# Linear attention layer: work on K ahead of work on Q, decays computed in the previous group's chunk loop, Z projected last

## The chip, the cores and the metric

The kernel runs on one core of one Trainium2 chip, as one program. The metric is device time in microseconds (us), from the median of several runs. The engines named below are TensorE (PE, with its weight loads PEld), VectorE (DVE), ScalarE (ACT), GpSimd (POOL) and SyncE (SP), which issues the DMAs. Each engine takes its instructions in the order in which they are written; semaphores order the engines against each other.

## The reference, cut to what matters

The program computes two transformer layers; the change is in the attention of the second one, a gated delta rule over 16 heads, two batches of 1024 tokens each and a width of 256:

```python
qkv = silu(causal_conv4(x @ Wqkv));  q, k, v = split(qkv);  z = x @ Wz
q, k = l2norm(q), l2norm(k)
def step(M, inp):                      # one token, every head
    M = M * exp(g_t)
    Mk = einsum('bhd,bhdv->bhv', k_t, M)
    M = M + einsum('bhd,bhv->bhdv', k_t, (v_t - Mk) * b_t)
    return M, einsum('bhd,bhdv->bhv', q_t, M)
out = out * rsqrt(mean(out**2) + EPS) * norm_w * silu(z);   return out @ Wout
```

## The kernel before

`attention1_heads` goes through 8 **groups** (`RUNS`): four heads of one batch each, `r // 2` choosing the heads and `r % 2` the batch. A group works chunk by chunk on 8 chunks of 128 tokens. Inside a chunk the recurrence is a triangular system per head, so a group has a front, in which everything that doesn't depend on the state is made for all chunks, and a chunk loop, in which the state is carried on.

The front in its order before: K's four heads are projected (`project`, L1570), the fourth tap of the convolution is taken by ACT (`last_tap`, L1806) and the other three by DVE (`conv`, L2036, three instructions a head). Between the heads PE makes two chunks of decays at a time (`decays`, L1589 and L1590; ACT's `exp_decays`, L1810). Then come Q's four heads, the sums of squares of K and Q by matmuls against a column of ones (`sums`, L1597), the gains (`k_gains`, L2046 to L2051), and, chunk by chunk, the products of K with K and with Q in one 128x256 matmul (`products`, L1604). POOL scales the decays by the gains ahead of that (L1992) and Q's columns by another decay behind it (L2001); DVE multiplies products and decays (`mask`, L2063 for K with K, L2065 for K with Q). The K-with-K blocks go to DRAM and back in another layout (SP, L1526 and L1528), and 32 by 32 triangles are inverted in place, the columns from 22 on by DVE (`invert`, L2077 and L2081), those ahead by POOL (L2010, L2014). The inverse goes back through DRAM (L1531, L1535) and is turned by DVE (`turn_blocks`, L2088). Around the inversion V is projected, convolved, turned (`turn_v`, L1612) and stored with a scale (`store_v`, L1831), and Z is projected (`project_z`, L1581) and stored (`store_z`, L1838). The pieces of the inverse are then joined (`level5`, `level6`, L1625 to L1653).

The chunk loop has, on PE, `state_k` (L1669), `state_q` (L1678), `solve` (L1687), `state_u` (L1696), `att_u` (L1703), `turn_k` (L1662), `turn_out` (L1710), the two levels for the next chunk, and `project_out` (L1719); `add_out` on DVE (L2144) ends a chunk.

What sets the order is the order of writing, and a list of PSUM buffers: the jobs of the front take the pairs of banks `h_pair0` to `h_pair2` in turn (`JOBS`, `PAIRS = 3`), and a job waits until the job three places ahead of it in the list has been read (`fill`, `wait_read`).

Of the kernel before, what the change touches and what calls it, by code (L numbers as in the profile page):

```python
# [24 lines left out]
P = 128  # L25
D = 256
# [1343 lines left out]
class Heads:  # L1370


    def __init__(self, nc, ctx):
# [38 lines left out]
        self.ps_tk = by_head(half[2])  # L1412
        self.ps_out = half[3][:, 0:D]
# [7 lines left out]
JOBS = [("K", 0), ("D", 0), ("K", 1), ("D", 1), ("K", 2), ("D", 2), ("K", 3), ("D", 3), ("Q", 0), ("Q", 1), ("Q", 2), ("Q", 3),  # L1421
        *[("A", ch) for ch in range(TB)],
        ("V", 0), ("V", 1), ("Z", 0), ("VT", 0), ("Z", 1), ("VT", 1), ("V", 2), ("V", 3), ("Z", 2), ("VT", 2), ("Z", 3), ("VT", 3)]
PAIRS = 3
MINUS_GAIN, ROOT, EPS_Q = range(3)


def attention1_heads(nc, core, t, gates, taps, into_dram):

    with ExitStack() as ctx:  # L1430
# [26 lines left out]
        COLUMN = {K_: KEY, Q_: 0, V_: 2 * KEY}  # L1457
        S_STEPS = 1 + (TB - 1) * 2

        def job(r, kind, i):  # L1460

            n = JOBS.index((kind, i))
            return n % PAIRS, r * len(range(n % PAIRS, len(JOBS), PAIRS)) + n // PAIRS + 1

# [28 lines left out]
        with nc.Block() as blk_:  # L1493
            @blk_.sync
            def _(sp):
# [8 lines left out]
                for r in range(RUNS):  # L1504
                    q, b = r // B, r % B
                    if r:
                        sp.wait_ge(added, r * TB)
                    sp.dma_start(h_.de[:, :, 1, :], into_dram[r].partition_broadcast(P)).then_inc(into_in, 16)
                    if b == 0:
                        sp.dma_start(h_.wo[:, :, :], Wout[:, q * QH:(q + 1) * QH, :]).then_inc(wo_in, 16)  # L1510
# [9 lines left out]
                    for part in range(2):  # L1520
                        sp.wait_ge(vp_ready, r * TB + part * 4 + 4)
# [18 lines left out]
            def _(pe):  # L1540
                pe.wait_ge(const_pool, 3)

                def wait_read(r, kind, i):

                    if kind in ("K", "Q", "V"):
                        pe.wait_ge(conv_ready, conv_units(r, kind, i))
                    elif kind == "D":
                        pe.wait_ge(dec_ready, r * (TB // 2) + i + 1)
                    elif kind == "A":
                        pe.wait_ge(att_ready, r * TB + i + 1)  # L1550
                    elif kind == "Z":
                        pe.wait_ge(z_stored, r * QH + i + 1)
                    else:
                        pe.wait_ge(v_stored, r * QH + i + 1)

                def fill(r, kind, i):
                    n, count = job(r, kind, i)
                    before = JOBS.index((kind, i)) - PAIRS
                    if before >= 0:
                        wait_read(r, *JOBS[before])  # L1560
                    return h_.pair[n], filled[n]

                def project(r, kind, h):
# [8 lines left out]
                    mm.then_inc(done, 1)  # L1572

                def project_z(r, i):
# [8 lines left out]
                    mm.then_inc(done, 1)  # L1583

                def decays(r, i):
                    to, done = fill(r, "D", i)
                    for k in range(2):
                        pe.wait_ge(trig_ready, r * TB + 2 * i + k + 1)
                        pe.matmul(to[:, k * 512:k * 512 + 512], core.tri[:, 0, :], flat(h_.trig[k]), start=True, stop=False)  # L1589
                        mm = pe.matmul(to[:, k * 512:k * 512 + 512], core.identb[:, :],  # L1590
                                       h_.below[:, :].unsqueeze(1).broadcast_to([P, QH, P]), start=False, stop=True)
                    mm.then_inc(done, 1)
# [7 lines left out]
                def products(r, ch):  # L1600
                    pe.wait_ge(q_silu, (r + 1) * QH)
                    to, done = fill(r, "A", ch)
                    for h in HS:
                        mm = pe.matmul(to[:, h * 256:h * 256 + 256], h_.kq[:, 0, h, chunk(ch)], h_.kq[:, :, h, chunk(ch)],  # L1604
                                       start=True, stop=True)
# [51 lines left out]
                def turn_k(r, ch):  # L1657
                    n = r * TB + ch
                    if ch:
                        pe.wait_ge(kd_ready, n)  # L1660
                    for h in HS:
# [61 lines left out]
                project(0, "K", 0)  # L1723
                for r in range(RUNS):
                    q, b = r // B, r % B
                    if r:
                        pe.wait_ge(added, r * TB)
                    decays(r, 0)
                    for h in range(1, QH):
                        project(r, "K", h)  # L1730
                        decays(r, h)
                    for h in range(3):
                        project(r, "Q", h)
                    for h in HS:
                        sums(r, h, k_sq, k_sum, h_.ps_sum[0])
# [3 lines left out]
                    for ch in range(TB):  # L1739
                        products(r, ch)  # L1740
                        if ch in (1, 3):
                            sums(r, 2 + ch // 2, q_sq, q_sum, h_.ps_sum[1])
                    project(r, "V", 0)
                    project(r, "V", 1)
                    project_z(r, 0)
                    turn_v(r, 0)
                    project_z(r, 1)
                    turn_v(r, 1)
                    project(r, "V", 2)
                    project(r, "V", 3)  # L1750
                    project_z(r, 2)
                    turn_v(r, 2)
                    project_z(r, 3)
                    turn_v(r, 3)
                    for kind, i in JOBS[-PAIRS:]:
# [3 lines left out]
                    level5_turned(r, 0)  # L1759
                    turn_k(r, 0)  # L1760
                    level5(r, 0)
                    level6_turned(r, 0)
# [3 lines left out]
                    for ch in range(TB):  # L1766
# [17 lines left out]
                        if ch:  # L1784
                            project_out(r, ch - 1)
# [1274 lines left out]
```

## Time and profile before

| | us |
|---|---|
| median of 3 runs (3498.44 to 3504.98) | 3500.49 |
| the profiled execution's own time | 3498.31 |
| its span, first to last instruction | 3496.3 |

| engine | busy us | share of the span |
|---|---|---|
| PE | 2735.9 | 78% |
| DVE | 1626.4 | 47% |
| ACT | 1135.0 | 32% |
| POOL | 881.7 | 25% |

The eight groups take 1776 us of the span, from 1184 to 2960, in nearly equal parts of about 222 us. The shares are means over stages that have different limits, so a part of a group is read from its own stretch of the trace: the stage windows give the length, the busy time of each engine and the granted clock of a stretch; the timeline gives each instruction with its start, its length, and in brackets how long its engine sat idle ahead of it and what ended that.

### The profile page before, as it was taken

Reading aid. Unit: us, or ns where it says so; the run is one execution under the profiler, and the core shown is the slowest. Engines: PE = TensorE matmul, PEld = TensorE weight load, DVE = VectorE, ACT = ScalarE, POOL = GpSimd, SP = SyncE. Lnnn points to the kernel's source line nnn. Section 1 sums busy time; section 2 is a strip of 40 time slices with the busy share of each in tenths; the row PEclk is TensorE's granted clock in tenths of the full one; section 3 lists DMA queues with packets and bytes.
Section 4 is the critical chain, followed back from the end, with each engine's and each line's share of the span. In section 5 each row is a group of like instructions: output and inputs, shape, how many; then the busy total and the mean of one; then the engine's idle time right before and its main releaser. Section 6 shows DMA issues by size and latency. Waiting matters only on the chain. (4 is left out here: it accounts for less than half of the span.)

```text
span 3496.3 us, 47512 instructions
## 1 busy us (share of the span) xinstructions
PE 2735.9 (78%) x15721; PEld 1823.3 (52%) x15722; DVE 1626.4 (47%) x3794; ACT 1135.0 (32%) x2785; POOL 881.7 (25%) x1139
## 2 busy tenths in 40 slices
PE   5276887651982879979889798897988978989986
PEld 3132333430652548656576565765757657655543
DVE  3397001562326364565645646446464464313336
ACT  3000664110001333334333343343333433653331
POOL 0300000055333140311403114032140321354430
PEclk9576998565555689989899898898988989999998
DMA  3996000021544110110101101011000010553322
GB/s 99 124 243 134 0 0 27 0 61 12 140 113 144 56 25 1 49 25 31 24 2 40 34 31 25 2 39 34 31 13 13 25 25 25 156 171 93 94 72 86
DMA packets 287132, 202.53 MB, mean 58 GB/s; under 512 B 126120, under 2 KB 256706, under 8 KB 286936
## 3 DMA queue, kind: packets, MB, share of 16 engines
q1 hardware_dynamic: 269338, 170.46, 18.9%
q0 software_dynamic: 14336, 23.26, 2.0%
q10 hardware_dynamic: 3264, 6.29, 1.6%
q8 instruction: 114, 1.87, 0.2%
q14 instruction: 80, 0.65, 0.1%
HBM read 129.34 MB, written 86.71 MB: 62 GB/s over the span
## 5 line engine op out<-in xcount | busy, mean ns | idle before, releaser
L1570 PE MATMUL h_pair<-xT,h_w 128*128 128x512 f32 x768 | 359.9, 620 | 12.6 <-DMA h_w<-in_L_attn_Wqkv 12.6
L2036 DVE SCALAR_TENSOR_TENSOR h_kq<-h_pair,l_taps,h_kq 128x1021 f32<-128x1021 f32 (+2 forms) x192 | 245.2, 1281 | 102.7 <-ACT h_kq L1806 98.2
L2020 POOL TENSOR_TENSOR h_temp<-h_temp,h_rms 128x512 f32<-128x512 f32 x64 | 66.5, 1039 | 886.3 <-ACT h_rms L1888 849.5
L1570 PEld LDWEIGHTS h_pair<-xT,h_w 128*128 128x128 f32 x768 | 152.3, 201 | 190.0 <-issue 184.5
L1597 PEld LDWEIGHTS h_pair<-ones,h_temp 128*128 128x128 f32 x1024 | 149.2, 233 | 28.5 <-ACT h_temp L1825 23.8
L1597 PE MATMUL h_pair<-ones,h_temp 128*128 128x1 f32 x1024 | 147.4, 278 | 17.2 <-ACT h_temp L1825 17.2
L1581 PE MATMUL h_pair<-h_w,xT 128*128 128x512 f32 x256 | 132.9, 667 | 16.0 <-DVE h_temp L2036 16.0
L482 PE MATMUL a_sc<-a_qs,a_ks 99*128 x384 | 105.4, 347 | 43.8 <-ACT x_tok L534 17.7
L1719 PE MATMUL h_pair<-h_wo,h_temp 128*128 128x256 f32 x512 | 129.4, 396 | 11.0 <-ACT h_temp L1895 11.0
L1604 PE MATMUL h_pair<-h_kq 128*128 128x256 f32 x512 | 137.7, 433 | 0.0
L2108 DVE SCALAR_TENSOR_TENSOR h_temp<-h_temp,l_gates,h_pair 128x128 f32<-128x128 f32 x224 | 62.8, 342 | 157.1 <-PE h_pair L1696 157.1
L2036 DVE SCALAR_TENSOR_TENSOR h_temp<-h_pair,l_taps,h_temp 128x1021 f32<-128x1021 f32 (+2 forms) x96 | 121.5, 1280 | 27.8 <-ACT h_temp L1806 25.6
L2731 POOL DMA_INDIRECT m_y<-x_yo,x_dest x96 | 97.3, 1014 | 146.5 <-ACT x_yo L2802 128.9
L1604 PEld LDWEIGHTS h_pair<-h_kq 128*128 128x128 f32 x512 | 110.7, 221 | 18.2
L1612 PE MATMUL h_pair<-ident,h_temp 128*128 128x128 f32 x256 | 40.6, 311 | 99.2 <-ACT h_temp L1815 99.2
L460 PE MATMUL a_sc<-a_ks,a_qs 96*128 x192 | 56.9, 387 | 72.3 <-DMA a_ks<-qk_parts 64.5
L1806 ACT ACTIVATE h_kq<-h_pair,l_taps 128x1024 f32<-128x1024 f32 x64 | 70.8, 1106 | 131.2 <-PE h_pair L1570 131.2
L570 DVE COPY a_ot<-a_o 128x1024 f32<-128x1024 f32 x8 | 9.8, 1224 | 222.0 <-PE a_o L492 222.0
L442 POOL COPY a_v_stat<-v_aug 128x544 f32 x8 | 5.3, 666 | 424.9 <-PE a_o L492 423.8
L1992 POOL TENSOR_TENSOR h_vx<-h_de,h_sc 128x512 f32<-128x512 f32 x64 | 64.2, 1039 | 188.8 <-issue 165.7
L1868 ACT ACTIVATE h_temp<-h_pair,h_sc 128x128 f32<-128x128 f32 x256 | 73.8, 367 | 115.9 <-PE h_pair L1687 115.8
L927 POOL DMA_INDIRECT m_x<-r_ext,r_out_rows x96 | 96.9, 1009 | 51.4 <-issue 29.0
(467 smaller groups left out, 6407.6 us busy)
## 6 DMA issues: line engine op xcount, KB each, us to landing
h_de<-l_into SPq DMA_DIRECT2D x8, 2048.0 KB, 7.6
m_x<-a_zero SPq DMA_DIRECT2D x1, 13824.0 KB
x_xg<-m_x SPq DMA_DIRECT2D x48, 288.0 KB, 2.9
m_y<-a_zero SPq DMA_DIRECT2D x1, 12288.0 KB
c_rows<-m_y SPq DMA_DIRECT2D x16, 768.0 KB, 4.4
o_rows<-m_y SPq DMA_DIRECT2D x16, 512.0 KB, 4.4
qk_parts<-a_parts SPq DMA_DIRECT2D x16, 384.0 KB, 3.5
a_qs<-qk_parts SPq DMA_DIRECT2D x12, 512.0 KB, 53.8
```

The source lines that it names most:

```text
L482: pe.matmul(sc[r][:, a:e], ks[0:AROWS, bh, s * P:(s + 1) * P], qs[0:AROWS, bh, s * P + a:s * P + e], start=True, stop=(a > 0), skip_group_ ...
L927: pool.indirect_dma_start(xbuf, bass.IndirectOffsetOnAxis(ap=out_rows[:, tile, k:k + 1], axis=0), ext[:, tile, :], None, bounds_check=SLOT ...
L1570: mm = pe.matmul(to[:, a:a + 512], h_.w[:, ty, c, h * DK:(h + 1) * DK], core.xT[:, c, b * T + a:b * T + a + 512], start=(c == 0), stop=(c ...
L1581: mm = pe.matmul(to[:, k * 512:k * 512 + 512], core.xT[:, c, at:at + P], h_.w[:, Z_, c, :], start=(c == 0), stop=(c == KC - 1))
L1597: mm = pe.matmul(ps[:, ch, h:h + 1], h_.sq[h % 2][:, chunk(ch)], core.ones[:, 0:1], start=True, stop=True)
L1604: mm = pe.matmul(to[:, h * 256:h * 256 + 256], h_.kq[:, 0, h, chunk(ch)], h_.kq[:, :, h, chunk(ch)], start=True, stop=True)
L1719: mm = pe.matmul(h_.ps_out, h_.ot[:, h, :], h_.wo[:, h, :], start=(h == 0), stop=(h == QH - 1), skip_group_check=True)
L1806: act.activation(store(kind, h), src[:, :], ACT.Copy, scale=tap(r, TYPE[kind], h, CONV - 1)).then_inc(tapped, 1)
L1868: step = act.activation(h_.u[:, h, :], h_.ps_u[g][:, u, :], ACT.Copy, scale=own(ch, MINUS_GAIN, h))
L2020: pool.tensor_tensor(h_.og, h_.og, spread(h_.rms[:, :], [P, QH, P]), ALU.mult).then_inc(og_ready, 1)
L2036: step = v.scalar_tensor_tensor(out=to[:, d:T], in0=h_.pair[n][:, 0:T - d], scalar=tap(r, ty, h, k), in1=to[:, d:T], op0=ALU.mult, op1=ALU ...
L2731: pool.indirect_dma_start(ybuf, bass.IndirectOffsetOnAxis(ap=dest[:, 2 * i + g:2 * i + g + 1], axis=0), yo[i % Y1_BUFS][:, g, :], None, bo ...
```

## The change

Every group still makes the same values. Moved are these parts:

- **Decays.** Those of the next group are made one chunk at a time in this group's chunk loop, behind `project_out` (PE), at the end of ACT's iteration (`exp_decays`, now one chunk) and ahead of the output's scale on POOL (`decay_rows`). Their PSUM is the bank of `turn_k`. The first group makes all eight in its front.
- **K first.** K's heads 0 to 2 of the next group are projected at the end of this group; the sums of K's squares are put between the matmuls of Q's heads 0 and 1. `products` is split: K with K for two chunks at a time (KK), ahead of Q's heads 2 and 3; K with Q (KQ) later. `mask` is split into `mask_k` and `mask_q`, which take two chunks an instruction.
- **Inversion.** On DVE it stands behind Q's convolutions and ahead of V's; on POOL ahead of the scaling of Q.
- **V and Z.** V's heads are turned and projected in alternation, Z comes last, and the first levels of chunk 0 stand between Z's jobs.
- **PSUM.** Four pairs of banks, and each job's pair is given by a table.

```diff
-PAIRS = 3
+PAIR_OF = {("K", 0): 0, ("K", 1): 3, ("K", 2): 2, ("K", 3): 0, ("Q", 0): 1, ("Q", 1): 2,
...
+PAIRS = 4
@@ SP
                     if r:
-                        sp.wait_ge(added, r * TB)
+                        sp.wait_ge(gated, r * TB)
                     sp.dma_start(h_.de[:, :, 1, :], into_dram[r].partition_broadcast(P)).then_inc(into_in, 16)
...
                     refill(("K", "Q"))
                     for part in range(2):
-                        sp.wait_ge(vp_ready, r * TB + part * 4 + 4)
+                        sp.wait_ge(vp_ready, r * NPAIR + part * 2 + 2)
@@ PE
+                def decays(r, ch):
+                    n = r * TB + ch
+                    to = h_.ps_dec[0 if r else 1 + ch % 2]
+                    pe.wait_ge(trig_ready, n + 1)
...
+                def products(r, kind, i):
+                    pe.wait_ge(k_silu if kind == "KK" else q_silu, (r + 1) * QH)
+                    to, done = fill(r, kind, i)
+                    for k in range(2):
+                        for h in HS:
+                            mm = pe.matmul(to[:, k * 512 + h * P:k * 512 + h * P + P], h_.kq[:, 0, h, chunk(2 * i + k)],
+                                           h_.kq[:, 0 if kind == "KK" else 1, h, chunk(2 * i + k)], start=True, stop=True)
                     mm.then_inc(done, 1)
...
                         if ch:
                             project_out(r, ch - 1)
+                        if ch and r + 1 < RUNS:
+                            decays(r + 1, ch - 1)
                     if r + 1 < RUNS:
                         project(r + 1, "K", 0)
                     turn_out(r, TB - 1)
+                    if r + 1 < RUNS:
+                        decays(r + 1, TB - 1)
                     project_out(r, TB - 1)
+                    if r + 1 < RUNS:
+                        project(r + 1, "K", 1)
+                        project(r + 1, "K", 2)
@@ POOL
                         pool.tensor_tensor(h_.xs[:, 0:m, m:SPLIT], h_.xs[:, 0:m, m:SPLIT], tmp, ALU.add).then_inc(inv_pool, 1)
                         inverse += 1
+                    pool.tensor_tensor(h_.sc[:, ROOT, :, :].rearrange("p c h -> p (c h)"), h_.sk[:, :, :].rearrange("p c h -> p (c h)"),
+                                       h_.phalf[:, 0:1].broadcast_to([P, SYS]), ALU.pow).then_inc(root_ready, 1)
+                    pool.wait_ge(into_in, (r + 1) * 16)
+                    for ch in range(TB):
+                        pair, count = job(r, "KQ", ch // 2)
+                        pool.wait_ge(filled[pair], count)
...
@@ DVE
                     conv(r, "Q", 0)
+                    k_gains(r)
                     conv(r, "Q", 1)
-                    k_gains(r)
+                    for i in range(NPAIR):
+                        mask_k(r, i)
                     conv(r, "Q", 2)
                     conv(r, "Q", 3)
-                    for ch in range(TB):
-                        mask(r, ch)
-                    q_eps(r)
+                    invert(r)
                     conv(r, "V", 0)
                     conv(r, "V", 1)
-                    invert(r)
+                    for i in range(NPAIR):
+                        mask_q(r, i)
+                    q_eps(r)
                     conv(r, "V", 2)
+                    turn_blocks(r)
                     conv(r, "V", 3)
+                    add_x01(r, 0)
```

PE, group 3, from Q's third head to V's first two, before (`h_pair` with its number is the PSUM pair that is written, `h_kq` holds K and Q, `h_w` the weights):

```order
L1570 MATMUL h_pair1<-xT,h_w 128x512 x4
L1597 MATMUL h_pair3<-ones,h_temp 128x1 x32
L1570 MATMUL h_pair2<-xT,h_w 128x512 x4
L1597 MATMUL h_pair3<-ones,h_temp 128x1 x16
L1604 MATMUL h_pair0<-h_kq 128x256 x4
L1604 MATMUL h_pair1<-h_kq 128x256 x4
L1597 MATMUL h_pair3<-ones,h_temp 128x1 x8
...
L1570 MATMUL h_pair2<-xT,h_w 128x512 x4
L1570 MATMUL h_pair0<-xT,h_w 128x512 x4
```

The same engine in a later group now, from the last matmul of Q's second head to the start of V's first head:

```order
L1579 MATMUL h_pair2<-xT,h_w 128x512
L1619 MATMUL h_pair3<-ones,h_temp 128x1 x4
L1647 MATMUL h_pair0<-h_kq 128x128 x8
L1647 MATMUL h_pair1<-h_kq 128x128 x8
L1647 MATMUL h_pair0<-h_kq 128x128 x8
L1647 MATMUL h_pair1<-h_kq 128x128 x8
L1579 MATMUL h_pair2<-xT,h_w 128x512 x4
L1579 MATMUL h_pair0<-xT,h_w 128x512 x4
L1639 MATMUL h_pair3<-ones,h_temp 128x1 x16
L1647 MATMUL h_pair1<-h_kq 128x128 x8
L1579 MATMUL h_pair2<-xT,h_w 128x512
```

The four KK jobs (L1647) now stand ahead of Q's heads 2 and 3 (L1579); two of them write a pair that the job two places ahead has filled, so they wait for `mask_k`.

ACT from V's third head to the last store of Z, before (`h_temp` holds V, `h_v` its stored form, `h_de` the gate from Z):

```order
L1806 ACTIVATE h_temp<-h_pair2,l1_taps 128x1024
L1806 ACTIVATE h_temp<-h_pair0,l1_taps 128x1024
L1815 ACTIVATE h_temp<-h_temp 128x1024
L1838 ACTIVATE h_de<-h_pair1 128x2x512
L1831 ACTIVATE h_v<-h_pair2,h_sc 128x128 x8
L1815 ACTIVATE h_temp<-h_temp 128x1024
L1838 ACTIVATE h_de<-h_pair0 128x2x512
L1831 ACTIVATE h_v<-h_pair1,h_sc 128x128 x8
```

The same place now:

```order
L1862 ACTIVATE h_temp<-h_pair2,l1_taps 128x1024
L1886 ACTIVATE h_v<-h_pair0,h_sc 128x128 x8
L1862 ACTIVATE h_temp<-h_pair1,l1_taps 128x1024
L1886 ACTIVATE h_v<-h_pair0,h_sc 128x128 x8
L1870 ACTIVATE h_temp<-h_temp 128x1024
L1892 ACTIVATE h_de<-h_pair0 128x2x512
L1900 ACTIVATE h_temp<-h_pair3 128x128
L1886 ACTIVATE h_v<-h_pair2,h_sc 128x128 x8
L1905 ACTIVATE h_xt<-h_pair3 32x4x32
```

`store_v` of heads 0 and 1 (L1886, from `h_pair0`) now stands behind the tap of heads 2 and 3 (L1862), and both turned heads use the same pair.

## Rows read from the trace of the kernel before

**Rows 1.** The page, its first line.
```profile
span 3496.3 us, 47512 instructions
```
**Rows 2.** Stage windows, group 3: length, busy PE, PEld, DVE, ACT, POOL, clock, DMA.
```profile
1834.17:1933.77 99.60, 93.33 (x369) 61.53 (x367) 52.87 (x62) 38.02 (x51) 38.35 (x41) 0.91 0.14 43
1933.77:1956.08 22.31, 14.88 (x40) 6.82 (x40) 20.21 (x64) 8.43 (x20) 11.47 (x31) 0.89 0.00 0
1956.08:1981.19 25.11, 13.52 (x84) 8.77 (x84) 12.79 (x14) 10.37 (x24) 0.00 (x0) 0.64 0.35 84
1981.19:2055.71 74.52, 70.87 (x773) 64.19 (x773) 33.46 (x102) 27.91 (x123) 6.24 (x6) 0.95 0.01 2
```
**Rows 3.** Timeline, K's heads: start, length, engine, line, shape, count, idle before.
```profile
1857.60 3.60 PE L1570 MATMUL h_pair<-xT,h_w 128*128 128x512 f32 x8
1861.03 1.02 PE L1589 MATMUL h_pair<-h_trig,tri 128*128 128x512 f32 x2
1861.23 1.11 ACT L1806 ACTIVATE h_kq<-h_pair,l_taps 128x1024 f32<-128x1024 f32 x1 [2.41 <-PE h_pair L1570]
1862.38 3.92 DVE L2036 SCALAR_TENSOR_TENSOR h_kq<-h_pair,l_taps,h_kq 128x1021 f32<-128x1021 f32 x3 [1.67 <-ACT h_kq L1806]
1863.18 3.60 PE L1570 MATMUL h_pair<-xT,h_w 128*128 128x512 f32 x8
```
**Rows 4.** Timeline, sums, scaling and masks.
```profile
1890.23 8.02 POOL L1992 TENSOR_TENSOR h_vx<-h_de,h_sc 128x512 f32<-128x512 f32 x8 [23.66 <-issue]
1904.85 0.69 DVE L2063 TENSOR_TENSOR h_vx<-h_pair,h_vx 128x512 f32<-128x512 f32 x1 [4.99 <-PE h_pair L1604]
1904.95 1.28 POOL L2001 TENSOR_TENSOR h_kq<-h_kq,h_de 128x512 f32<-128x512 f32 x1 [1.32 <-PE h_pair L1604]
1898.21 5.42 POOL L1994 TENSOR_TENSOR h_sc<-h_sk,h_phalf 128x32 f32<-128x32 f32 x1
1907.40 1.84 PE L1597 MATMUL h_pair<-ones,h_temp 128*128 128x1 f32 x16
```
**Rows 5.** Way through DRAM: SP's waits in group 3, then the timeline.
```profile
SPq L1499 <- PE h_pair L1570: 44.2, 2, 27.6
1913.56 10.63 SPq L1526 DMA_DIRECT2D h_vs_dram<-h_vx  x8
1929.36 0.24 POOL L2010 TENSOR_TENSOR h_tmp_p<-h_vs,h_xs 128x21 f32<-128x21 f32 x1 [6.51 <-DMA h_vs<-h_vs_dram]
```
**Rows 6.** Lock of DVE and POOL: two timeline rows, then one line's times.
```profile
1934.68 0.45 DVE L2081 TENSOR_TENSOR h_xs<-h_xs,h_tmp_v 128x60 f32<-128x60 f32 x1
1953.68 0.22 DVE L2081 TENSOR_TENSOR h_xs<-h_xs,h_tmp_v 128x60 f32<-128x60 f32 x1
L1173 DVE TENSOR_TENSOR m_base<-m_base,c_half x16: 424/425/1906, 1054.0 to 1105.5; 128x256 f32<-128x256 f32 x16
```
**Rows 7.** Timeline behind the inversion, then a stage window as in Rows 2.
```profile
1961.12 1.97 PE L1612 MATMUL h_pair<-ident,h_temp 128*128 128x128 f32 x8 [12.33 <-ACT h_temp L1815]
1963.85 5.84 PE L1581 MATMUL h_pair<-h_w,xT 128*128 128x512 f32 x8 [0.77 <-DVE h_temp L2036]
1970.65 2.17 ACT L1831 ACTIVATE h_v<-h_pair,h_sc 128x128 f32<-128x128 f32 x8
1951.10:1968.20 17.10, 6.32 (x13) 3.42 (x14) 11.87 (x27) 5.08 (x11) 0.00 (x0) 0.50 0.42 92
```
**Rows 8.** Timeline of the chunk loop and of its end.
```profile
1992.81 1.16 PE L1669 MATMUL h_pair<-h_temp,h_kq 128*128 128x128 f32 x8
2011.41 0.68 PE L1653 MATMUL h_pair<-h_vx,h_temp 64*64 64x64 f32 x8 [0.48 <-ACT h_temp L1859]
2012.02 1.99 PE L1719 MATMUL h_pair<-h_wo,h_temp 128*128 128x256 f32 x8
2013.85 1.05 PE L1669 MATMUL h_pair<-h_temp,h_kq 128*128 128x128 f32 x8
2064.36 3.60 PE L1570 MATMUL h_pair<-xT,h_w 128*128 128x512 f32 x8
```

More of the change, by code:

```diff
@@ L1457, in attention1_heads @@
         COLUMN = {K_: KEY, Q_: 0, V_: 2 * KEY}
+        dec_ps = one("dec_ps")
         S_STEPS = 1 + (TB - 1) * 2
         def job(r, kind, i):
-            n = JOBS.index((kind, i))
-            return n % PAIRS, r * len(range(n % PAIRS, len(JOBS), PAIRS)) + n // PAIRS + 1
+            n = PAIR_OF[kind, i]
+            same = [j for j in JOBS if PAIR_OF[j] == n]
+            return n, r * len(same) + same.index((kind, i)) + 1
         def conv_units(r, kind, h):
@@ L1557, in fill, with project @@
                     n, count = job(r, kind, i)
-                    before = JOBS.index((kind, i)) - PAIRS
-                    if before >= 0:
-                        wait_read(r, *JOBS[before])
+                    same = [j for j in JOBS if PAIR_OF[j] == n]
+                    if same.index((kind, i)):
+                        wait_read(r, *same[same.index((kind, i)) - 1])
                     return h_.pair[n], filled[n]
-                def project(r, kind, h):
+                def project(r, kind, h, beside=None):
                     ty, b = TYPE[kind], r % B
@@ L1582, in project_z @@
                                            start=(c == 0), stop=(c == KC - 1))
[L1583 to L1592, printed above, removed]
+                            if (k, c) == (1, KC - 1):
+                                mm.then_inc(done, 1)
@@ new lines, in k_pair_sums, with part @@
+                def k_pair_sums(r, first):
+                    def part(n):
+                        h = first + n // 2
+                        if n % 2 == 0:
+                            pe.wait_ge(k_sq, r * QH + h + 1)
+                        for ch in range((n % 2) * 4, (n % 2) * 4 + 4):
+                            mm = pe.matmul(h_.ps_sum[0][:, ch, h:h + 1], h_.sq[h % 2][:, chunk(ch)], core.ones[:, 0:1],
+                                           start=True, stop=True)
+                        if n % 2:
+                            mm.then_inc(k_sum, 1)
+                    return part
@@ new lines, in q_head_sums, with part @@
+                def q_head_sums(r, h):
+                    def part(n):
+                        if n == 0:
+                            pe.wait_ge(q_sq, r * QH + h + 1)
+                        for ch in range(n * 2, n * 2 + 2):
+                            mm = pe.matmul(h_.ps_sum[1][:, ch, h:h + 1], h_.sq[h % 2][:, chunk(ch)], core.ones[:, 0:1],
+                                           start=True, stop=True)
+                        if n == 3:
+                            mm.then_inc(q_sum, 1)
+                    return part
@@ L1986, in _ @@
                     pool.memset(flat(h_.xs[:, :, :])[:, 0:BLK * BLK:BLK + 1], 1.0).then_inc(xs_eye, 1)
+                for ch in range(TB):
+                    decay_rows(0, ch)
+                for r in range(RUNS):
+                    clear_xs(r)
                     if r:
```

228 lines of the change are left out of this document (124 added, 104 removed), and 3 rows, old and new, of the table PAIR_OF.

## The prediction, made before the kernel was run

> **What bounds the kernel now.** I read the page first for the length [rows 1], then cut one of the eight equal groups, the fourth (group 3, 221.5 us), into stages at four events [rows 2]; all times below count from the first event, the start of `state_k` of the previous group's last chunk. The front takes 99.60 us with PE busy for 93.33 of them, so PE bounds it. The inversion takes 22.31, DVE busy for 20.21: DVE bounds it. Behind the inversion stand 25.11 us with PE busy for 13.52 at a clock of 0.64 of full: there a chain through ACT, DVE and the DMAs binds, and PE works between its level of 1.2 and that of 2.4 GHz. The loop takes 74.52 with PE busy for 70.87, so it is PE's.
>
> Then the timeline, stage by stage, gives the prices. A head's projection has a pitch of 3.43 (1857.60 to 1861.03) and a pair of decays one of 2.15 (to 1863.18), so 1.07 a chunk; a tap takes ACT 1.11, a convolution DVE 3.92 [rows 3]. `mask` takes DVE 0.69, and one head's sums PE 1.84 (1.70 in a row) [rows 4]. SP waits 27.6 us a group for a projection before it can refill a buffer, and the last K-with-K block leaves for DRAM at 1913.56, 15.8 us before POOL can start its inversion [rows 5]. A DVE instruction of two SBUF inputs takes 0.45 with POOL busy and 0.22 alone; on another line one of 0.42 once took 1.91 [rows 6]. Behind the inversion PE idles 12.33, and its eight turns take 1.97 and Z's head 5.84 instead of 3.60, in a stretch granted half the clock, 0.50 [rows 7]. In the loop a chunk takes 10.52 (two chunks, 1992.81 to 2013.85), with a single idle of 0.48; the first chunk takes 11.62 at the lower clock; `project_out` has a pitch of 1.83, and K's first head starts at 2064.36, 8.65 after zero [rows 8].
>
> **The loop.** PE idles only 0.48 a chunk, so a decay of 1.07 there counts in full: six of them between the two events, +6.4. The first chunk has neither `turn_out` (0.4, my estimate), `project_out` (1.83) nor the idle, and full clock is likely by then, since PE runs densely behind the inversion for longer: 8.15 against 11.62, −3.5. Together 77.5, +3.0 a group; bounds from 0, if the idles and ACT hide them, to +6.4. The last group makes none: −3.5.
>
> **The front.** PE is at 8.65 where K's first head used to start; a decay brings it to 9.72, K0 to 13.15, then `turn_out`, a decay, a wait of 0.5 and `project_out` to 17.0. K1 to K3 at 3.43 end at 27.3. Q0 and Q1, each with two heads' sums at 1.70 [rows 4], end at 41.0. From here PE waits: the chain is now tap and convolution. K1 is tapped at 21.75 and three convolutions end at 33.5; ACT's silu, square and the next tap, 1.05 each as a tap of that shape, end at 36.75; Q0's convolution 40.7, silu and tap 42.85, Q1's convolution 46.8 with `k_gains` inside the gaps. Two-chunk masks, 1.22 each (0.15 fixed and twice 0.54, from 0.69), end at 48.05 and 49.25. KK2 must wait for the first, and PE stands still from 45 to 48.35. KK3 ends and its mask at 53.35; Q2 projects 51.95 to 55.4, Q3 to 58.8; their convolutions, DVE 3.92 each with the tap ahead, end at 64.6. The stop of 3.3 at KK2 can bring PE's clock down as the 12.33 did; it costs 0 to 4, I take 1.8. So the inversion can start at 66.4 against 99.60: **−33.2**. The K-with-K blocks leave at 53.4 and are back 7.2 later (the 15.8 of [rows 5] less the rest of its eight sends, worked from their 10.63), at 60.6, ahead of 66.4.
>
> **The inversion.** POOL's scaling of Q for two pairs (1.28 each, [rows 4]) now falls behind its own columns and beside DVE's last ones, and each holds up DVE as in [rows 6]: +2.2, taken from both less one DVE slot; bounds 0 and +5.2 (two of 1.28 for each of two pairs). 24.5 against 22.31. The power on POOL (5.42, [rows 4]) now ends inside the inversion too. I take nothing for it: a long DVE line under it before was not stretched that I could see, but its upper bound is 5.42, and that is a rival. The Trainium skill (SBUF — State Buffer, Who interferes with whom) says that a DVE instruction with two SBUF inputs contends with a GpSimd instruction that reads SBUF, and that whoever holds the shared ports blocks the other for its whole instruction. The trace agrees for 0.45 against 0.22 and for 1.91 against 0.42; by the rule the power would lock as well, and the rival's 3540 would be the time.
>
> **Behind the inversion.** Before, half of this work lay ahead of the inversion or under it. Now what remains for PE is a chain of jobs that take their PSUM pair from one another. KQ1 waits until V0's convolution (3.92) has read its pair and runs to 7.6 at half the clock (16 matmuls of 0.21, twice the 1.05 for eight of [rows 8]); KQ2 waits for V1's convolution and ends at 11.4; KQ3, `turn_v` of head 0 and V2 reach 18.4. Then ACT takes the tap (1.11) and `store_v` (2.17, [rows 7]) before the one pair for both turned heads is free: PE idles 3.6. `turn_v` 1 (0.9) and V3 (3.43 and 1.7 of lower clock) reach 28.1; 3.6 idle again; Z0 with 1.7 more reaches 36.8. Behind it Z1 to Z3 (10.3), two turns (0.9 each), and the last store, a table load, the two levels and their copies (4.9) end at **53.8 against 25.11, +28.7**. Bounds: 43.8, if the tap and store run under PE and the clock stays; 64, if all of V and Z projects at half clock. The Trainium skill (TensorE: Matmul & The Clock Gate, Why this matters for your kernels) warns of idle gaps between bursts of matmuls, which bring the engine back to its lower level; the trace agrees with the 12.33 of idle followed by 0.50, and by that warning each 3.6 of idle costs the next projection half its pace, which the 1.7 and 1.7 above carry.
>
> **Uneven groups.** SP issues in order: in groups 1, 3 and 5 it refills K's and Q's buffers for the next pair of groups, behind Q3 (about 60.8), ahead of the way through DRAM. Eight refills at about 0.5 and 5.6 of transfer bring the triangles at 70.2, 3.8 late; POOL and DVE then invert at once (+1), and the scaling falls behind the inversion (−2.2): +2.6 each, +7.8. Group 0 still makes eight decays in its front, less what it makes no longer twice: +5.6 (eight at 1.07 less 3 of idle).
>
> **The sum.** Seven later groups at −33.2 + 2.2 + 28.7 = −2.3: −16.1. Seven loops of +3.0 and one of −3.5: +17.5. Group 0's front +5.6, the uneven ones +7.8. Together **+14.8**, on the profiled execution's 3498.3 (span 3496.3 and 2.0 around it): **3513 us**. The median of the runs shown, 3500.5, lies 2.2 higher, inside their spread, and I add nothing for it.
>
> **Rivals.**
> 1. *TensorE keeps its clock.* Without the falls at KK2 (1.8), in KQ1 and KQ2 (1.3 each) and in V3 and Z0 (1.7 each) a group is 7.8 shorter: 8 × 7.8 = 62, **3451**, faster. For it: behind the inversion PE now has projections in a row where it had one, and the front runs at 0.91 with its short waits [rows 2]. Against: that stretch before stands at 0.50 [rows 7], and the waits I count are of that kind. [...]
> 2. *The decays in the loop cost nothing,* as ACT and POOL and not PE set the loop after all: 7 × 6.4 = 45 less, **3468**. For it: ACT and DVE end each chunk's last waits. Against: 0.48 idle in 10.52.
> 3. *The power locks DVE as the scaling does:* 5.42 more in the five groups whose triangles come in time, 27, **3540**. For it: both its operands lie in SBUF like those of [rows 6]. Against: its free width is 32, and nothing that ran beside it was visibly long.
> 4. *V and Z project at half clock throughout:* five of the seven late projections 1.7 more, 8.5 × 8 = 68, **3581**. For it: Z's 5.84. Against: they now follow each other.
>
> **How the numbers follow.** Chances: the forecast 0.45, rivals 1 to 4 0.21, 0.08, 0.14 and 0.12. The forecast's own range is 3490 to 3535 (the front's 1.8 between 0 and 4, and ±1.5 a group in the chain behind). A measurement tells from no change what differs by some 0.2%, so "same" is 3493.5 to 3507.5. Of the forecast's 0.45, 0.07 lie below and 0.13 inside; with rivals 1 and 2 faster is 0.36, same with a hundredth of rival 4 is 0.14, slower 0.50. The range 3450 to 3560 leaves out most of rival 4 and of rival 1's lower half.
>
> **What would show it.** Right: in a middle group the inversion on DVE begins 64 to 68 after `state_k`, in groups 1, 3 and 5 about 70; DVE's inversion takes 24 to 25; from its end to `state_k` of chunk 0 pass 50 to 58, with two idles of PE near 3.6 ended by ACT; a loop chunk takes 11.6. Wrong: a loop chunk near 10.5 (rival 2); a clock over 0.9 behind the inversion (rival 1); an inversion of 29 (rival 3); or a stop of PE that I didn't see, in the front above all, where Q2 and Q3 wait for KK, or at the loop's end, where K1 and K2 need buffers that the refill must have filled.

## The result and the profile after

The changed kernel takes 3487.38 us, the kernel before 3503.81 us in the same comparison: a ratio of 0.9954, 95% interval 0.994 to 0.9969, so 11 to 21 us faster. The forecast was 3513, slower. The profiled executions differ by 10.9 us (3487.4 against 3498.3), at the small end of that interval. The page's first line of the changed kernel answers to [rows 1]:

```profile
span 3485.6 us, 48530 instructions
```

The spans differ by 10.7 us, but the eight groups by more. Their first four matmuls start here, in the kernel before and then now:

```profile
1177.26 3.75 PE L1570 MATMUL h_pair<-xT,h_w 128*128 128x512 f32 x4 [12.63 <-DMA h_w<-in_L_attn_Wqkv]
...
1181.32 3.75 PE L1579 MATMUL h_pair<-xT,h_w 128*128 128x512 f32 x4 [12.68 <-DMA h_w<-in_L_attn_Wqkv]
```

What lies ahead is the same program in every kernel here, and this projection starts at 1175.1 to 1182.3 in their profiles. The 4.1 us that it starts later now lie within that spread and can't be put down to the change. The last `state_k` of the last loop starts at 2930.41 instead of 2943.18, 12.8 earlier: the groups themselves are 16.8 us shorter, close to the 16.4 between the medians. Another 2.1 go to the stages behind the loops, which the change doesn't touch either and which last 552 to 557 us.

Stage windows of the changed kernel, cut at the events of [rows 2] (length, busy PE, PEld, DVE, ACT, POOL, clock, DMA share, GB/s). First group 4, whose weights are not refilled:

```profile
2059.59:2124.64 65.05, 58.35 (x287) 40.11 (x285) 39.23 (x41) 31.06 (x52) 14.71 (x20) 0.97 0.20 57
2124.64:2149.04 24.40, 14.74 (x64) 10.45 (x64) 22.30 (x64) 4.34 (x4) 19.91 (x35) 0.78 0.00 0
2149.04:2200.38 51.34, 38.92 (x188) 23.89 (x188) 25.90 (x25) 20.89 (x46) 8.47 (x7) 0.85 0.11 21
2200.38:2278.10 77.72, 74.03 (x792) 63.98 (x791) 34.27 (x103) 28.54 (x120) 12.23 (x12) 1.00 0.01 2
```

Then group 3, one of the three odd groups with a refill, its front and its inversion:

```profile
1837.76:1907.75 69.99, 62.06 (x304) 43.82 (x303) 39.33 (x42) 33.17 (x54) 11.58 (x9) 0.94 0.22 61
1907.75:1930.63 22.88, 11.01 (x49) 6.72 (x47) 20.79 (x63) 2.23 (x2) 19.63 (x43) 0.80 0.00 1
```

Set beside [rows 2]: the front fell from 99.60 to 65.05 (69.99 in the odd group), the part behind the inversion doubled from 25.11 to 51.34, and the loop rose from 74.52 to 77.72. A group of 222 us moves 35 us from one place to another, and what is left over decides the sign. Against the same group before it is −3.6 to −3.8 in groups 2, 4 and 6, +0.3 to +0.6 in 1, 3 and 5, −9.5 in the last. The first has +2.5 from its first projection on (+6.6 with the later start).

The timeline of the changed kernel, group 4, shows three places. The front's stop, and the end of the inversion:

```profile
2105.60 2.34 DVE L2132 TENSOR_TENSOR h_vx<-h_pair,h_vx 128x1024 f32<-128x1024 f32 x2
2106.96 5.41 PE L1647 MATMUL h_pair<-h_kq 128*128 128x128 f32 x32 [2.75 <-DVE h_vx L2132]
...
2138.89 5.58 POOL L2074 TENSOR_TENSOR h_sc<-h_sk,h_phalf 128x32 f32<-128x32 f32 x1
...
2142.76 0.25 DVE L2150 TENSOR_TENSOR h_tmp_v<-h_vs,h_xs 128x90 f32<-128x90 f32 x1
...
2144.44 2.54 POOL L2081 TENSOR_TENSOR h_kq<-h_kq,h_de 128x512 f32<-128x512 f32 x2
2144.67 1.17 DVE L2154 TENSOR_TENSOR h_xs<-h_xs,h_tmp_v 128x60 f32<-128x60 f32 x1
```

TensorE stops 2.75 us for the first mask, and the third and fourth K-with-K products then take 5.41 us (3.82 for the first two). Under POOL's power (5.58) DVE's instruction of 128x90 takes 0.25; under the scaling of Q the one of 128x60 takes 1.17, against 0.22 in [rows 6]. And behind the inversion, which ended at 2149.04:

```profile
2153.01 8.24 PE L1647 MATMUL h_pair<-h_kq 128*128 128x128 f32 x48 [12.39 <-DVE h_temp L2105]
2161.96 3.60 PE L1579 MATMUL h_pair<-xT,h_w 128*128 128x512 f32 x8
2165.66 1.11 ACT L1862 ACTIVATE h_temp<-h_pair,l_taps 128x1024 f32<-128x1024 f32 x1 [7.88 <-PE h_pair L1579]
2166.67 2.16 ACT L1886 ACTIVATE h_v<-h_pair,h_sc 128x128 f32<-128x128 f32 x8
2168.98 1.94 PE L1655 MATMUL h_pair<-ident,h_temp 128*128 128x128 f32 x8 [3.42 <-ACT h_v L1886]
2170.71 4.12 PE L1579 MATMUL h_pair<-xT,h_w 128*128 128x512 f32 x8
2178.25 5.37 PE L1593 MATMUL h_pair<-h_w,xT 128*128 128x512 f32 x8 [3.42 <-ACT h_v L1886]
```

Twice TensorE waits 3.42 us for `store_v` (L1886), which stands on ACT behind a tap (L1862) that itself waits for TensorE. ACT had sat idle 7.88 us ahead of that tap, in the last 3.5 of them with the turned head already in PSUM.

### The profile page after: what moved, and what is told of

Its sections match the earlier page's. It is cut to its first block and busy times, and to the rows that moved or that the text cites. A ratio compares the mean times of both kernels' runs of the same rounds, so it can differ in the third digit from the quotient of the medians.

```text
span 3485.6 us, 48530 instructions
## 1 busy us (share of the span) xinstructions
PE 2683.3 (77%) x16233; PEld 1797.2 (52%) x16234; DVE 1635.8 (47%) x3730; ACT 1137.3 (33%) x2817; POOL 874.6 (25%) x1107
## 5 line engine op out<-in xcount | busy, mean ns | idle before, releaser
L1579 PE MATMUL h_pair<-xT,h_w 128*128 128x512 f32 x768 | 378.6, 623 | 13.4 <-DMA h_w<-in_L_attn_Wqkv 12.7
L1647 PE MATMUL h_pair<-h_kq 128*128 128x128 f32 x1024 | 167.5, 337 | 159.1 <-DVE h_temp L2105 111.8
L1647 PEld LDWEIGHTS h_pair<-h_kq 128*128 128x128 f32 x1024 | 159.3, 248 | 163.5 <-issue 138.0
L1579 PEld LDWEIGHTS h_pair<-xT,h_w 128*128 128x128 f32 x768 | 140.6, 199 | 129.6 <-issue 127.6
L1593 PE MATMUL h_pair<-h_w,xT 128*128 128x512 f32 x256 | 125.5, 642 | 27.0 <-ACT h_v L1886 27.0
L1862 ACT ACTIVATE h_kq<-h_pair,l_taps 128x1024 f32<-128x1024 f32 x64 | 70.9, 1107 | 134.5 <-PE h_pair L1579 134.5
L2058 POOL TENSOR_TENSOR h_vx<-h_de,h_sc 128x1024 f32<-128x1024 f32 x32 | 59.7, 1897 | 216.6 <-issue 193.6
L534 ACT ACTIVATE x_tok<-a_sc 128x1024 f32<-128x1024 f32 (+3 forms) x128 | 82.8, 701 | 70.6 <-PE a_sc L485 69.7
L1764 PEld LDWEIGHTS h_pair<-h_wo,h_temp 128*128 128x128 f32 x512 | 92.7, 191 | 25.0 <-ACT h_temp L1949 11.6
L482 PEld LDWEIGHTS a_sc<-a_qs,a_ks 99*128 x384 | 34.7, 99 | 137.1 <-issue 130.8
L547 DVE TENSOR_REDUCE a_row_max<-a_sc 128x128 f32 (+3 forms) x128 | 74.6, 615 | 63.6 <-PE a_sc L462 62.8
```

Source lines behind the costliest of these rows:

```text
L482: pe.matmul(sc[r][:, a:e], ks[0:AROWS, bh, s * P:(s + 1) * P], qs[0:AROWS, bh, s * P + a:s * P + e], start=True, stop=(a > 0), skip_group_ ...
L534: act.activation(pt[g][s % 2][:, 0:w], sc[r][:, 0:w], ACT.Exp, scale=T ** -0.5).then_inc(pt_ready[g], 1)
L547: v.tensor_reduce(row_max[:, bh, tb:tb + 1], ring[r][:, 0:(tb + 1) * P], AX, ALU.max).then_inc(sc_read[r], 1)
L1579: mm = pe.matmul(to[:, a:a + 512], h_.w[:, ty, c, h * DK:(h + 1) * DK], core.xT[:, c, b * T + a:b * T + a + 512], start=(c == 0), stop=(c ...
L1593: mm = pe.matmul(to[:, k * 512:k * 512 + 512], core.xT[:, c, at:at + P], h_.w[:, Z_, c, :], start=(c == 0), stop=(c == KC - 1))
L1647: mm = pe.matmul(to[:, k * 512 + h * P:k * 512 + h * P + P], h_.kq[:, 0, h, chunk(2 * i + k)], h_.kq[:, 0 if kind == "KK" else 1, h, chunk ...
```

## The experiments

Each kernel but the last five is the changed kernel with one edit. All ratios are to the kernel before, which ran beside them.

**Decays back in the front.** The loop loses its decays; each group makes eight between K's second and third head, in two PSUM banks by turns, and K's third head waits until ACT has read the last of them.

```diff
-                        if ch and r + 1 < RUNS:
-                            decays(r + 1, ch - 1)
...
                         project(r + 1, "K", 1)
+                        for ch in range(TB):
+                            decays(r + 1, ch)
+                        pe.wait_ge(dec_ready, (r + 2) * TB)
                         project(r + 1, "K", 2)
```

> The changed kernel with one part undone: no decays in the chunk loop; every group makes its eight between K's second and third head, as group 0 does. Theory, TensorE bounds both places: the loop falls from 77.7 to about 71.3 us (6 x 1.07), and the front, whose convolutions now wait for K's third head, grows from 65.0 to 70 to 72; a group stays within 1 us of the changed kernel, about 3487 us in all (0 to 10 either way). Rival, the front has room for the decays beside its waits: front 66 at most, about 5 us a group less, some 3450. Second rival, the loop hides them: loop stays near 77, front +6, some 3530.

Measured: 3508.45 us, ratio 1.0029 (1.0019 to 1.004), slower than before and some 26 us slower than the changed kernel (0.0075 of the time). Front and loop of group 4, and in the timeline of the next front its first decays, a later one, and the projection behind them:

```profile
2063.08:2137.75 74.67, 65.90 (x305) 42.62 (x303) 39.68 (x43) 33.04 (x49) 21.88 (x26) 0.97 0.18 50
...
2213.74:2285.03 71.29, 67.59 (x774) 61.13 (x773) 33.39 (x102) 27.86 (x123) 6.25 (x6) 1.00 0.01 2
```

```profile
2303.96 1.02 PE L1606 MATMUL h_pair<-h_trig,tri 128*128 128x512 f32 x2
...
2306.37 1.12 PE L1606 MATMUL h_pair<-h_trig,tri 128*128 128x512 f32 x2
...
2314.51 7.99 PE L1579 MATMUL h_pair<-xT,h_w 128*128 128x512 f32 x18 [0.69 <-ACT h_de L1860]
```

The loop gives back 6.4 (77.72 to 71.29), as expected, but the front grows by 9.6 (65.05 to 74.67) and not by 5 to 7. Eight decays in a row take 10.55 us (2303.96 to 2314.51), 1.3 each where TensorE alone needs 1.07. POOL paces them: it makes two of their rows in 2.12 us and starts a pair only every 2.52, after a wait for TensorE, which waits for the row in turn; ACT waits for TensorE at each one. The last exponential then holds K's third head up by 0.69. The two decays that the changed kernel has in this front cost 2.1, so 8.4 of the 9.6 are the decays' own; the other 1.2 was not traced. So in the loop they cost their full price of 6.4 a group, and yet the move is worth 3 us a group. The theory was right on the loop; its total and both rivals missed.

**Stores ahead of taps.**

```diff
-                    last_tap(r, "V", 2)
                     store_v(r, 0)
-                    last_tap(r, "V", 3)
+                    last_tap(r, "V", 2)
                     store_v(r, 1)
+                    last_tap(r, "V", 3)
```

> The changed kernel with ScalarE's store of V's heads 0 and 1 ahead of the tap of heads 2 and 3. Theory, the two idles of TensorE of 3.42 us behind V's third and fourth head, and the lower clock after them (1.7 and 1.7), come from that order: the part from the end of the inversion to the first state_k falls from 51.3 to 41 to 44 us, so 8 x 8.5 = 68 less, 3410 to 3430 us. Rival, the way of the inverse through DRAM and its turning by VectorE ends this part: 46 or more there, 3440 or more.

Measured: 3400.77 us, ratio 0.9728 (0.9709 to 0.9747); the span is 88.6 below the changed kernel's, and the eight groups, from their first projection to the last `state_k`, are 80.8 shorter. Windows of group 4, the front and the part behind the inversion; then the timeline there:

```profile
2013.49:2076.94 63.45, 56.74 (x287) 38.50 (x285) 39.25 (x41) 31.06 (x52) 14.82 (x20) 1.00 0.21 58
2101.21:2143.88 42.67, 35.89 (x188) 22.79 (x188) 25.82 (x25) 21.11 (x46) 8.46 (x7) 0.88 0.14 26
```

```profile
2060.86 3.81 PE L1647 MATMUL h_pair<-h_kq 128*128 128x128 f32 x32 [2.75 <-DVE h_vx L2132]
...
2117.95 1.04 PE L1655 MATMUL h_pair<-ident,h_temp 128*128 128x128 f32 x8
...
2123.19 3.75 DVE L2161 STREAM_TRANSPOSE h_xt<-h_vx 32x1024 f32<-32x1024 f32 x3
2127.05 0.65 PE L1668 MATMUL h_pair<-h_xt,h_vx 32*64 32x32 f32 x16 [1.19 <-issue]
```

Both stops are gone, the turn takes 1.04 instead of 1.94, and 51.34 became 42.67; over the eight groups this part gives 68.1 us, the 68 that were expected. TensorE's 1.19 us of idle end where DVE has turned the inverse (2126.94), so that rival holds only from here on. Some 13 more came unforeseen from the fronts, 1.6 in a group with no refill: the same stop of 2.75 us is there, but the products behind it take 3.81 and not 5.41, at a clock of 1.00 instead of 0.97. The 1.6 is the price of the lower clock for these 32 matmuls; a stop of the same length brings it in one kernel and not in the other.

**Triangles ahead of the refill.** SP's `refill(("K", "Q"))` is written behind the transfer of the triangles.

```diff
-                    refill(("K", "Q"))
                     for part in range(2):
...
                     sp.dma_start(h_.vs[:, :, :], vs_dram).then_inc(vs_in, 16)
+                    refill(("K", "Q"))
```

> The changed kernel with SyncE's refill of K's and Q's weights behind the transfer of the triangles. Theory, the refill in front of them delays the inversion in groups 1, 3 and 5: there the front falls from 70.2 to 65.0 and the inversion rises from 22.9 to 24.4, so 3.6 x 3 = 11 less, about 3476 us. Rival, the transfers themselves take that long: no change in these fronts, 3487.

Measured: 3476.29 us, ratio 0.9937 (0.9921 to 0.9954); the span is 10.9 lower. Front and inversion of group 3:

```profile
1833.66:1898.68 65.02, 58.31 (x287) 40.07 (x285) 39.24 (x41) 31.06 (x52) 14.64 (x19) 0.97 0.21 65
1898.68:1923.17 24.49, 14.73 (x64) 10.46 (x64) 22.39 (x64) 4.34 (x4) 19.93 (x35) 0.78 0.00 1
```

The odd group became an even one: 69.99 and 22.88 turned into 65.02 and 24.49. The refill's place in SP's queue was the cause.

**Scaling behind the inversion.** POOL waits for DVE's last inversion step before it scales Q; the power stays.

```diff
                     pool.wait_ge(into_in, (r + 1) * 16)
+                    pool.wait_ge(inv_dve, (r + 1) * INV_DVE)
```

> The changed kernel with GpSimd's scaling of Q held until VectorE has ended its inversion; the power stays where it is. Theory, the two scalings hold up two instructions of VectorE by 0.95 us each and the power holds up none: the inversion falls from 24.4 to 22.4 in groups 0, 2, 4, 6 and 7, nothing in the others, 10 less in all, about 3477 us. Rival, the power locks too: the inversion stays above 23. Second rival, the scaling is then late for the products' bank or the loop: the gain comes back behind the inversion.

Measured: 3469.34 us, ratio 0.9915 (0.9899 to 0.9932); the span is 13.3 lower. Inversion of group 4, and the part behind it:

```profile
2119.15:2141.74 22.59, 14.75 (x64) 10.46 (x64) 20.49 (x64) 4.34 (x4) 17.42 (x34) 0.80 0.00 0
2141.74:2191.13 49.39, 36.89 (x189) 22.18 (x189) 25.86 (x26) 20.89 (x46) 10.90 (x9) 0.89 0.12 22
```

24.40 became 22.59 with the power still inside: the scaling held DVE up, the power doesn't. The second rival fell. 49.39 instead of 51.34 is again the clock (0.89 instead of 0.85): the last two K-with-Q products end 0.6 earlier, and the turn and the head behind the first 3.42 of idle ran at full clock here:

```profile
2161.08 1.06 PE L1655 MATMUL h_pair<-ident,h_temp 128*128 128x128 f32 x8 [3.42 <-ACT h_v L1886]
```

**The three edits together.** The last three diffs in one kernel.

> The three edits together: ScalarE's stores of V ahead of the taps, the refill behind the triangles, the scaling of Q behind VectorE's inversion. Theory, each acts in a place of its own and they add up: fronts near 63.5 us in every group, inversions 22.5, 42.5 behind them, loops 77.7, so 26 less than with the stores alone, a span near 3371 us and a ratio to the kernel before near 0.965. Rival, the scaling, now held until the inversion ends, stands on the shortened way to the loop: behind the inversion 44 or more, and half of the 26 is gone.

Measured: 3399.77 us, ratio 0.9707 (0.9691 to 0.9723), a span of 3395.8: 1 us below the stores alone, not 26. The eight groups are 9.6 shorter than there (1658.7 against 1668.3); the stages ahead of them and behind took 8 us more in this profile. The inversions are 22.4 to 22.7, the fronts 63.4 to 65.1, and 41.6 to 42.3 stand behind the inversion, so the rival fell as well. What went of the 26 is in the loops, which are 17.5 longer in all. Windows of group 4's loop and of its first 11 us, then TensorE ahead of that loop and at its start:

```profile
2140.50:2221.22 80.72, 77.06 (x792) 66.85 (x791) 34.36 (x103) 28.66 (x120) 12.22 (x12) 0.96 0.01 2
...
2140.50:2151.87 11.37, 10.88 (x103) 9.88 (x101) 3.93 (x12) 2.81 (x12) 0.00 (x0) 0.70 0.01 1
```

```profile
2138.21 0.68 PE L1688 MATMUL h_pair<-h_xt,h_vx 64*64 64x64 f32 x8 [1.11 <-ACT h_de L1892]
...
2139.90 0.68 PE L1696 MATMUL h_pair<-h_vx,h_temp 64*64 64x64 f32 x8 [0.43 <-ACT h_temp L1913]
2140.50 1.91 PE L1714 MATMUL h_pair<-h_temp,h_kq 128*128 128x128 f32 x8
```

The first chunk runs partly at the lower level: `state_k` takes 1.91 where it took 1.16, and the loop 3.0 more, in six of eight groups. Ahead of it TensorE had waited 1.11 and 0.43 us around small matmuls of level 6. It waits as long ahead of every loop of the changed kernel and of the four kernels with one edit, and none of their loops is slow.

**TensorE kept busy in the inversion, too long.** The three edits, and

```diff
+                    pe.wait_ge(k_plus, r + 1)
+                    for _n in range(22):
+                        pe.matmul(h_.pair[3][:, 0:512], h_.w[:, V_, 0, 0:P], core.xT[:, 0, 0:512], start=True, stop=True)
                     for i in range(1, NPAIR):
                         products(r, "KQ", i)
```

> The three edits, and 22 matmuls of 128x512 that nobody reads, put behind V's second head, so that TensorE is busy for about 9 of the 11 to 12 us that it waits during the inversion. Only the clock behind the inversion can change. Theory, the second product of K with Q then runs at the full clock, but the third waits for V1's convolution, 7.7 us behind the inversion, either way: the part behind the inversion falls by 0.5 to 1.0 us a group, 4 to 8 less than the three edits. Rival, the step of the prediction (1.7 for each of two products): 3.4 a group, 27 less. Second rival, the extra matmuls end too late and push the products back: slower.

Measured: 3428.95 us, ratio 0.9789 (0.9773 to 0.9806). I had the price wrong: each of the 22 runs as two instructions of 0.43.

```profile
2110.10 19.13 PE L1794 MATMUL h_pair<-xT,h_w 128*128 128x512 f32 x44
2129.06 5.52 PE L1647 MATMUL h_pair<-h_kq 128*128 128x128 f32 x48
```

They end 8 us late, which is the second rival. One thing it shows none the less: the 48 products in a row take 5.52 at full clock, not the 8.24 of the changed kernel.

**Another pair for the third K-with-K product.** The three edits, and KK2 on pair 2, Q2 on 0, Q3 on 2; pairs 0 and 2 swapped behind.

```diff
-           ("KK", 0): 0, ("KK", 1): 1, ("KK", 2): 0, ("KK", 3): 1, ("Q", 2): 2, ("Q", 3): 0,
+           ("KK", 0): 0, ("KK", 1): 1, ("KK", 2): 2, ("KK", 3): 1, ("Q", 2): 0, ("Q", 3): 2,
```

> The three edits, and another table of PSUM pairs: the third product of K with K takes the pair of Q's second head, free when that convolution ends, and Q's third head the pair of the first product; pairs 0 and 2 change places in all jobs behind. Theory, TensorE's stop ahead of the third product falls from 2.75 to about 1.4 us because it no longer waits for the first mask, and the convolutions of Q's last heads, which end the front, come as much earlier: front 62.0 to 62.3 instead of 63.5, 8 x 1.3 = 10 less. Rival, VectorE's masks and convolutions set the end of the front by themselves: no change.

Measured: 3384.5 us, ratio 0.9666 (0.965 to 0.9683). The front is 62.79 in groups 1 to 7, 0.65 less than the 63.45 at full clock, half of what was expected: the stop is 1.86 in two pieces.

```profile
2053.29 2.02 PE L1647 MATMUL h_pair<-h_kq 128*128 128x128 f32 x16 [1.62 <-DVE h_kq L2106]
2055.55 2.02 PE L1647 MATMUL h_pair<-h_kq 128*128 128x128 f32 x16 [0.24 <-DVE h_vx L2133]
```

The eight groups are 10.7 us shorter than with the three edits (the spans differ by 15.4), near the 10 expected, and that is in part luck: half of it came from elsewhere. No front has the slow products, where two had them, and four of the first seven loops have a slow first chunk instead of six, though the last has one now (74.23).

**Level 6 ahead of Z's last head.** As the last, and the stop ahead of the loop filled:

```diff
                     turn_v(r, 3)
+                    pe.wait_ge(eps_ready, r + 1)
+                    level6_turned(r, 0)
                     project_z(r, 3)
...
                     store_v(r, 3)
+                    copy_y6(r, 0)
                     store_z(r, 3)
                     act.preload_act_table_set(EXP_LN_SET)
-                    copy_y6(r, 0)
```

> The three edits and the other table of pairs, and at the end of the part behind the inversion another order: the first half of level 6 and its copy ahead of Z's last projection, the table load of ScalarE behind them, so that TensorE no longer stops for 1.1 and 0.4 us ahead of the loop. Theory, TensorE's clock falls at the start of a loop where this stop lets it, which costs 3.0 us (loop 80.7 instead of 77.7, in four groups, and 74.2 instead of 71.3 in the last): loops 77.7 everywhere and 71.3, and 40 to 40.5 behind the inversion instead of 42.0; 8 x 1.8 and 5 x 3.0, 29 less, a span near 3351 us. Rival, the three edits lengthen the loop in another way, by the late scaling of Q that state_q waits for: loops stay at 80.7 and the span falls by 14 alone.

Measured: 3353.9 us, ratio 0.9571 (0.9553 to 0.9589), a span of 3352.8. Behind the inversion, and the loop of group 4:

```profile
2076.66:2116.71 40.05, 34.43 (x188) 21.64 (x189) 25.57 (x26) 19.74 (x45) 10.93 (x9) 0.91 0.14 27
2116.71:2194.43 77.72, 74.03 (x792) 63.99 (x791) 34.37 (x104) 29.91 (x122) 12.23 (x12) 1.00 0.01 2
```

The span fell by 27.6, where 29 were expected. All loops are 77.7 and the last 71.3, with the late scaling still in, so that rival fell (the kernel with the late scaling alone had no slow loop either). With the stop ahead of the loop, 11 of 16 loops were slow in the three edits together and in the kernel with the other pair; without it none of eight is. That the stop let the clock fall fits this, but is not shown: the same stop stands ahead of all the fast loops of the other kernels above. This kernel beats both others.

**The same, with 11 matmuls that nobody reads.**

```diff
+                    pe.wait_ge(k_plus, r + 1)
+                    for _n in range(11):
+                        pe.matmul(h_.pair[3][:, 0:512], h_.w[:, V_, 0, 0:P], core.xT[:, 0, 0:512], start=True, stop=True)
```

> As the kernel with the other end, and 11 matmuls of 128x512 that nobody reads behind V's second head (9.5 us; 22 took 19.1 and pushed the products back). Theory as for 22: the second product of K with Q runs at full clock, the third waits for V1's convolution, 0.5 to 1.0 us a group behind the inversion, 4 to 8 in all. Rival, the prediction's step of 3.4 a group: 27 less.

Measured: 3349.73 us, ratio 0.9569 (0.9551 to 0.9586). By the ratios it can't be told from the last; by the stage, the part behind the inversion is 40.0 to 40.1 in every group instead of 40.05 to 41.14, 0.4 less in the mean. The window of group 4 and TensorE behind the inversion, which ended at 2074.21:

```profile
2074.21:2114.26 40.05, 36.14 (x196) 21.32 (x195) 25.56 (x25) 19.77 (x45) 10.96 (x9) 1.00 0.14 27
```

```profile
2078.18 2.02 PE L1647 MATMUL h_pair<-h_kq 128*128 128x128 f32 x16 [0.92 <-DVE h_temp L2110]
2082.01 3.81 PE L1647 MATMUL h_pair<-h_kq 128*128 128x128 f32 x32 [1.80 <-DVE h_temp L2110]
```

With a full clock throughout, the first of the three late products (16 matmuls) takes 2.02, and TensorE then waits 1.80 for V1's convolution. What the clock gives, this wait takes back.

## Why the prediction was wrong

It forecast +14.8 to the end of the last loop and −12.8 was measured: 27.6 too much, with the sign turned. By its own steps, over all groups (the prediction writes its +5.6 for group 0's front alone and has no term for the rest of that group; measured is the group from its first projection to its loop):

| step | forecast | measured | part of the miss |
|---|---|---|---|
| behind the inversion, groups 1 to 7 | +200.9 | +181.5 | −19.4 |
| front, groups 1 to 7, with the late triangles | −221.0 | −226.6 | −5.6 |
| inversion, groups 1 to 7 | +11.8 | +9.0 | −2.8 |
| group 0 up to its loop | +5.6 | −1.0 | −6.6 |
| stages ahead of group 0, not changed | 0 | +4.1 | +4.1 |
| loops | +17.5 | +20.3 | +2.8 |

- **Behind the inversion** is the step that failed, and alone it turns the sign (14.8 − 19.4 = −4.6). Its order of events held: two idles of TensorE, ended by ACT's store, 3.42 each where 3.6 was forecast. The mis-sized term is the K-with-Q products: I put KQ1 and KQ2 at half the clock throughout and had the third end at 14.05 behind the inversion (18.4 less a turn and a head). It ended at 12.05 in group 4, and at 11.7 to 12.1 in all seven. Stage windows of the three products there, TensorE's instructions of L1647 alone (busy PE and PEld, clock, DMA):

```profile
2153.00:2156.84 3.84, 3.76 (x17) 3.50 (x17) 0.50 0.99 125
2156.84:2159.30 2.46, 2.46 (x16) 2.46 (x17) 0.74 0.02 7
2159.30:2161.09 1.79, 1.79 (x18) 1.76 (x16) 1.00 0.00 0
```

The first ran at half the clock, and that cost nothing: the second waits for V1's convolution and starts 7.80 behind the inversion, as it does in the last kernel (2082.01), where the first takes 2.02. The second took 2.46, as the clock rose in the midst of it, where I had some 3.6 (7.8 to 11.4); the third with the turn and the head took 6.1, where I had 7.0. At full clock throughout the third ends at 11.44 (2085.65 in the last kernel), so the clock costs 0.6 there and not the 2.6 of my first rival (1.3 for each of two). Over the seven groups the products' earlier end is 14.6 of the 19.4, which by itself takes the forecast's +14.8 to about nothing; two idles, 0.2 shorter each, are 2.5 more.
- **The front** was held by what I named, the chain of taps and convolutions and the stop at KK2: 2.75 for 3.3, and a clock price of 1.6 for 1.8. The chain was 1.15 too long: 64.6 without the clock's price, 63.45 measured where the clock stayed.
- **The inversion** held: 24.40 for 24.5 in groups 2, 4 and 6, 22.9 for 23.3 in the odd ones; the scaling's lock was shown by moving it.
- **Group 0** was forecast 6.6 too dear. Its front fell by 27.3 from the first projection on, its inversion grew by 2.0 and the part behind by 24.2; the prediction's eight decays less 3 of idle were not tested apart.
- **The uneven groups** held: 70 for 70.2, and the refill's place was shown to be the cause.
- **The loop** held: 77.72 for 77.5, 71.3 for 71 in the last group.
- **The rivals.** TensorE keeping its clock (rival 1) was priced 7.8 a group. The clock did fall at KK2, ahead of KQ1 and in V3 and Z0, so that case as told fell; but its price at KQ1 and KQ2 was 0.6 for 2.6, which is why the time lies on its side. Decays that cost nothing (rival 2) fell: the loop without them is 6.4 shorter. What I didn't ask is what they cost elsewhere, 9.6 in the front. The power that locks (rival 3) fell, with the inversion at 22.59 around it. Half clock throughout (rival 4) fell: V2 took 3.60.

The events came in the order forecast, and the answer was wrong: the sum is 15 us left over from terms of some 220 on either side, and an error of 2 us a group in one of them, 0.9% of a group, decides. With that in view the chance of slower, 0.50, was too high for the sum's own uncertainty: the range of 3490 to 3535 around the forecast was too narrow on the fast side, though 3487.38 lies inside the whole one. The signs set for "right" were all met (in group 4 the inversion starts at 65.0 and takes 24.4, 51.3 us with two idles follow, a loop chunk takes 11.56), and yet they could not tell +14.8 from −12.8: the band of 50 to 58 behind the inversion alone is 8 us a group wide, 56 over seven groups. A smaller reading: of SP's waits in [rows 5], 27.6 is the longer of two, 44.2 together; nothing in the sum hung on it.

The Trainium skill (SBUF — State Buffer, Who interferes with whom) says that a DVE instruction with two SBUF inputs contends with a GpSimd instruction that reads SBUF, and calls the shared ports an exclusive lock. The trace agrees for the scaling, 1.17 for 0.22, and differs for the power: both its inputs lie in SBUF, it lasts 5.58, and DVE's instructions of two inputs under it take 0.25. Here the measurement decides.

## What to carry to other kernels

When a change moves much work and leaves a small sum, look for the waits that it makes new before you sum: two stores ahead of two taps on one engine were worth 2.3% of this kernel, five times the change's own gain. An instruction whose input is ready belongs ahead of one that waits for the engine that it holds up. A lower clock costs only what isn't under another wait, so price it at the next event that ends a wait, not over the instructions that run slowly. And a span also holds what stages outside the change do: here their spread, some 7 us ahead and 5 behind, is of the size of the effect, so read the effect between events of the changed stages.

## What was unexpected of the hardware

- A stop of 2.75 us of TensorE was followed by products at the lower level (5.41 us for 32 matmuls) in every group of one kernel and at the full one (3.81) in every group of another. The same held for an idle of 3.42: the turn behind it took 1.94 or 1.06. Stops of 1.11 and 0.43 us around small matmuls ahead of the loop were followed by 1.2 GHz in 11 groups of two kernels (3.0 us each) and by 2.4 GHz in their other five and in every group of six kernels more. The length of the stop alone doesn't decide it, and what does is not settled by these runs; but an edit in one stage gave or took 1.6 to 3.0 us in another that it didn't touch.
- POOL's power on 128x32 takes 5.58 us and holds up nothing on DVE; a scaling of 1.27 us beside DVE adds 0.95 to each of two DVE instructions.
